# Cosine attention: the two key halves of the second queries' weights added on GpSimd, and the denominator matmuls over 256 columns a head

## What was changed

GpSimd adds, for the second queries (128 to 255), the weights over the first keys and those over the last keys, and stores the sums in a new tile `both` (in room of wqkvf): two instructions of 128x512 for each half of the heads, behind one small one. The denominators of these queries are then the product with the sum alone: 128 columns instead of twice 128, with a wait on `both_done`. The numerators keep their columns; their loop is only written apart. The splitting of the tokens on GpSimd is put between the sums of the two halves.

```diff
+        both_done = sem("both_done")
+        both = wqkvf[:, 1024:].rearrange("p (h o n) -> p h o n", h=2, o=2)
...
-                for what in range(2):
-                    for k in range(TPB):
-                        for r in range(HG):
-                            h = HG * g + r
-                            w = weights3(2 * g + r // 2, r % 2, k)
-                            if what == 0:
...
-                                last = nc.tensor.matmul(bank[5][32 * r:32 * r + 32, k * P:S], ones3[:, g, :], w,
-                                                        start=(k == 0 and g == 0), stop=(k == 1 and g == HG - 1),
-                                                        skip_group_check=True)
-                    last.then_inc(num_ready, 1)
+                for k in range(TPB):
+                    for r in range(HG):
...
+                last.then_inc(num_ready, 1)
+                for part in range(TPB):
+                    if part == 1:
+                        pe.wait_ge(both_done, b.count(4, 2 * (g // 2) + 2))
+                    for r in range(HG):
+                        q = (2 * g + r // 2) % 4
+                        w = weights3(2 * g + r // 2, r % 2, 0)[:, 0:P] if part == 0 else both[:, g // 2, r % 2, q * P:(q + 1) * P]
+
+                        last = nc.tensor.matmul(bank[5][32 * r:32 * r + 32, part * P:(part + 1) * P], ones3[:, g, :], w,
+                                                start=(part == 0 and g == 0), stop=(g == HG - 1), skip_group_check=True)
+                last.then_inc(num_ready, 1)
...
-            def cosformer(b):
+            def add_halves(b, half):
+                pool.wait_ge(s3_taken, b.count(UNITS, 6 * half + 6))
+                nc.gpsimd.tensor_tensor(beat[:, 1 + half:2 + half], mhalf[:, 0:1], mhalf[:, 0:1], op=ALU.add)
+
+                wait(pool, num_ready, b.count(8, 4 * half - 4) if not b.fixed() or b.index() > 0 else 0)
+                for odd in range(2):
+                    u = 6 * half + odd
+                    nc.gpsimd.tensor_tensor(both[:, half, odd, :].rearrange("p (c q n) -> p c q n", c=2, n=P),
+                                            ET3[:, u:u + 3:2, :].rearrange("p c (q n) -> p c q n", n=S)[:, :, :, P:S],
+                                            ET3[:, u + 4, :].rearrange("p (c q n) -> p c q n", c=2, n=P),
+                                            op=ALU.add).then_inc(both_done, 1)
+
+            def cosformer(b, beside={}):
                 nxt2, prev = b.plus(2), b.plus(-1)
                 if nxt2.valid():
                     fetch_experts(nxt2)
...
+                for half in range(2):
+                    if half in beside:
+                        beside[half]()
+                    if half == 1 and nxt2.valid():
+                        split_tokens(nxt2)
+                    if b.valid():
+                        add_halves(b, half)
+                if nxt2.valid():
                     keep_sum(nxt2)
                 if prev.valid():
                     deviations(ln3_step, prev.count(6, 6), rstd3_step, TPB, prev.count(2, 0))
...
-            deviation_pre(0)
-            deviation_pre(1)
-            cosformer(last_b)
+            cosformer(last_b, {0: lambda: deviation_pre(0), 1: lambda: deviation_pre(1)})
```

More of the change, by code:

```diff
@@ L1058, in weigh3 @@
                     wait(pe, den_step, b.count(7, -6))
-                for what in range(2):
-                    for k in range(TPB):
-                        for r in range(HG):
-                            h = HG * g + r
-                            w = weights3(2 * g + r // 2, r % 2, k)
-                            if what == 0:
[L1065 to L1069, removed]
-                                last = nc.tensor.matmul(bank[5][32 * r:32 * r + 32, k * P:S], ones3[:, g, :], w,
-                                                        start=(k == 0 and g == 0), stop=(k == 1 and g == HG - 1),
-                                                        skip_group_check=True)
-                    last.then_inc(num_ready, 1)
+                for k in range(TPB):
+                    for r in range(HG):
+                        rows = slice(DH1 * (r % 2), DH1 * (r % 2 + 1))
+                        last = nc.tensor.matmul(bank[4][rows, (r // 2) * S + k * P:(r // 2 + 1) * S],
+                                                Vc[:, b.rem % 2, k, HG * g + r, :], weights3(2 * g + r // 2, r % 2, k),
+                                                start=(k == 0 and r < 2), stop=(k == 1), skip_group_check=True)
+                last.then_inc(num_ready, 1)
[8 more added lines that the diff above has]
+                last.then_inc(num_ready, 1)
             def spread3(b, v):
@@ L2123, in cosformer, with split_tokens @@
                     deviations(ln3_step, prev.count(6, 6), rstd3_step, TPB, prev.count(2, 0))
+            def split_tokens(nxt2):
+                finish_sum(nxt2)
+                wait(pool, p3_ready, nxt2.count(UNITS, -UNITS))
+                pool.wait_ge(c_copied, nxt2.count(1, 1))
+                nc.gpsimd.tensor_tensor(beat[:, 0:1], mhalf[:, 0:1], mhalf[:, 0:1], op=ALU.add)
+                at = nxt2.count(S)
+                x = XT[:, at:at + S] if nxt2.fixed() else XT[:, bass.ds(at, S)]
+                hi, lo = xt3[:, nxt2.rem % 2, 0, :], xt3[:, nxt2.rem % 2, 1, :]
+                nc.gpsimd.tensor_copy(hi, x).then_inc(xt3_done, 1)
+                pool.wait_ge(xt3_done, nxt2.count(2, 1))
+                nc.gpsimd.tensor_tensor(beat[:, 0:1], mhalf[:, 0:1], mhalf[:, 0:1], op=ALU.add)
+                nc.gpsimd.tensor_tensor(lo, x, hi.bitcast(F32), op=ALU.subtract).then_inc(xt3_done, 1)
             cosformer(Batch(-1, 2))
```

## The computation

```python
Qc, Qs = relu(Q) * cosw, relu(Q) * sinw
Kc, Ks = relu(K) * cosw, relu(K) * sinw
def step(carry, inp):                 # over the 256 tokens, causal
    S_cos, S_sin, z_cos, z_sin = carry
    ...
    num = einsum('bhi,bhij->bhj', qc, S_cos) + einsum('bhi,bhij->bhj', qs, S_sin)
    den = sum(qc * z_cos + qs * z_sin, axis=-1)
    den = maximum(den, 1e-06)[..., None]
    return (..., num / den)
out = out.reshape(B, T, H * dh) @ Wo + bo
```

## The kernel as it stood

| what | before |
|---|---|
| median of 3 runs | 1180.06 us |
| the profiled execution: its time / its span | 1181.08 / 1179.2 us |
| mean granted TensorE clock, as a share of full | 0.946 |
| busy over the span: PE / PEld / DVE / ACT / POOL | 91% / 68% / 61% / 37% / 38% |
| PE busy, 640 to 1060 us, a 30 us stretch | 28.04 to 30.00 us |
| POOL busy, in the same stretches | 2.63 to 7.80 us |
| numerator matmuls (L1066), share of the chain that ended last | 8% |
| denominator matmuls (L1071), share of the chain that ended last | 4% |
| denominator matmuls (L1071), count and first to last start | 1024, 621.2 to 1106.6 us |

### One profiled run, no edit

The page is one execution under the profiler, slowest core; times in us unless marked ns, Lnnn a source line. Parts: engine busy times, 40 slices in busy tenths (PEclk is TensorE's granted clock), DMA queues, the critical chain, the costliest instruction groups (busy, mean ns, idle before and its releaser), DMA issues.

```text
span 1179.2 us, 27131 instructions
## 1 busy us (share of the span) xinstructions
PE 1070.0 (91%) x9568; PEld 799.7 (68%) x9568; DVE 716.8 (61%) x1742; ACT 432.4 (37%) x919; POOL 450.4 (38%) x881
## 2 busy tenths in 40 slices
PE   3678888887989999999979999999999999998996
PEld 2345555554669788888766777777777777775775
DVE  2668898885176344444345666666666666666753
ACT  1155666665342223232443222222232323320364
POOL 3156777766461444533142222221222222201364
PEclk7679999998679999999989999999999999998999
DMA  4766334441320211122200000000000000000001
GB/s 110 155 139 134 85 82 86 79 86 54 79 72 1 81 53 53 52 54 51 97 19 10 10 10 11 11 12 4 8 11 11 11 11 10 10 2 1 1 28 45
DMA packets 56708, 54.21 MB, mean 46 GB/s; under 512 B 8255, under 2 KB 47551, under 8 KB 56583
## 3 DMA queue, kind: packets, MB, share of 16 engines
q1 hardware_dynamic: 46074, 38.95, 13.9%
q0 software_dynamic: 4320, 8.86, 3.1%
q10 hardware_dynamic: 6192, 4.74, 1.6%
HBM read 36.96 MB, written 15.56 MB: 45 GB/s over the span
## 4 chain that ended last, share of the span: by engine, by line
PE 77%; DVE 10%; DMA 5%; issue 4%; ACT 2%; POOL 1%; SPq 0%; DVEq 0%; ACTq 0%; POOLq 0%
PE bank L1021 9%; PE bank L1043 9%; PE bank L1066 8%; PE bank L957 6%; PE bank L1093 5%; PE bank L1028 5%; PE bank L1071 4%; PE bank L934 4%; DVE nm L1226 4%; PE bank L723 3%; PE bank L944 3%; PE bank L1140 2%; PE bank L1150 2%; DMA maxscr<-nmt 2%; PE bank L932 2%
## 5 line engine op out<-in xcount | busy, mean ns | idle before, releaser
L1532 DVE TENSOR_TENSOR ET<-bank,dtab 128x512 f32<-128x512 f32 x192 | 128.3, 683 | 93.4 <-PE bank L1043 93.0
L1226 DVE TENSOR_REDUCE nm<-bank 128x2 f32<-128x512 f32 (+1 forms) x192 | 123.2, 683 | 50.0 <-PE bank L684 49.1
L1721 ACT ACTIVATE ET<-bank 128x512 f32<-128x512 f32 x192 | 110.3, 597 | 93.8 <-PE bank L703 92.4
L1021 PE MATMUL bank<-xt,wqkv 128*128 128x256 f32 x768 | 122.9, 302 | 11.3 <-POOL xt L2120 5.2
L1021 PEld LDWEIGHTS bank<-xt,wqkv 128*128 128x128 f32 x768 | 101.3, 196 | 36.0 <-issue 18.9
L1857 ACT ACTIVATE arenaB<-bank 128x512 f32<-128x512 f32 x62 | 37.1, 598 | 226.1 <-PE bank L1071 181.6
L1043 PE MATMUL bank<-arenaA 64*128 64x128 f32 (+1 forms) x1024 | 113.4, 352 | 5.6 <-DVE ET L1532 5.6
L2057 POOL DMA_INDIRECT spare<-x,idx x71 | 67.4, 949 | 114.2 <-PE bank L922 93.2
L1066 PE MATMUL bank<-ET,arenaC 128*64 128x256 f32 (+1 forms) x1024 | 99.5, 338 | 0.0
L1043 PEld LDWEIGHTS bank<-arenaA 64*128 64x128 f32 x1024 | 77.2, 191 | 29.2 <-issue 13.8
L1868 ACT ACTIVATE arenaA<-bank,bq 128x256 f32<-128x256 f32 x128 | 60.8, 475 | 97.2 <-PE bank L1021 97.2
(11 more groups left out here) (223 smaller groups left out, 2202.2 us busy)
## 6 DMA issues: line engine op xcount, KB each, us to landing
scr<-arenaC SPq DMA_DIRECT2D x16, 384.0 KB, 3.0
arenaA<-scr SPq DMA_DIRECT2D x32, 192.0 KB
y<-spare SPq DMA_DIRECT2D x71, 64.0 KB
arenaA<-scr SPq DMA_DIRECT2D x32, 128.0 KB
w<-in_w ACTq DMA_DIRECT2D x16, 256.0 KB, 5.1
arenaC<-in_xT SPq DMA_DIRECT2D x16, 128.0 KB, 2.8
arenaA<-scr SPq DMA_DIRECT2D x32, 64.0 KB
x<-X SPq DMA_DIRECT2D x4, 512.0 KB, 5.4
```

Source lines behind the costliest of these rows:

```text
L1021: last = nc.tensor.matmul(ps[:, k * S:(k + 1) * S], wqkv[v][:, k, j * P:(j + 1) * P], x[:, u, :], start=(n == 0), stop=(n == 2))
L1226: nc.vector.tensor_reduce(out, bank[2 + i % 2][:, :].rearrange("p (h k) -> p h k", k=keys), axis=AX.X, op=ALU.max, negate=True).then_inc(m ...
L1532: nc.vector.tensor_tensor(ET3[:, j, :].rearrange("p (h q) -> p h q", h=shape[1]), bank[2 + j % 2][:, :].rearrange("p (h q) -> p h q", h=sh ...
L1721: nc.scalar.activation(ET[:, 3 * g + u, :], bank[i % 2][:, :], ACT.Exp, scale=DK0 ** -0.5).then_inc(exp_done, 1)
```

## On the chip

The edit hardly moved the run time (+0.34%).

| | before | after |
|---|---|---|
| median of 20 runs each | 1182.22 us (1172.24 to 1186.14) | 1184.91 us (1180.57 to 1190.60) |
| ratio after / before | | 1.0034, 95% interval 1.0018 to 1.0049 |
| span of the profiled execution | 1179.2 us | 1184.3 us |
| PE, share of the chain that ended last | 77% | 65% |
| DVE, share of that chain | 10% | 17% |

The change makes the kernel 0.3% slower, and it was forecast to make it about 10 us faster. The spans of two single executions don't measure this: the first output projection of the stage starts anywhere from 656.33 to 665.40 us in the seven executions profiled here. The last row of the table is the distance between the output projections of neighbouring sequences, from their first starts in the timeline: 659.47, 690.05, 720.63 and 751.21 us before, 662.96, 694.01, 724.96 and 756.26 us after.

What follows compares the result with a forecast made beforehand. The prediction took TensorE to bound the kernel: 0.15 us saved in each of 64 denominator groups, 9.6 us, with no new wait, gave 1170.5 us, 8 times in 10 between 1164 and 1180.

Steps and rivals of the forecast that it cites:

- TensorE is the pace: In the changed stage, TensorE is busy in all 30 us of nearly every stretch; waits run from one of its groups to the next.
- The size of that gain: Denominator groups on TensorE: 0.22 us a group at best, 0.15 us taken for each of 64 groups, 9.6 us.
- The scores that the forecast leaned on: TensorE's score matmuls: eight instructions over 256 columns 1.06 us, sixteen over 128 columns 1.09 us, read as 2 ns more a load.
- GpSimd has the room: Four additions a sequence at about 1.26 us each fit on GpSimd, busy for under 8 us in a stretch of 30.
- The forecast's own times: Half 0's sums there at about 931.5 us, TensorE's group asking for them starts at 932.67 us: about 1.3 us to spare.
- So I expect no new wait. Nothing else on the chain moves: On the chain of waits through TensorE, the added sums cause no new wait and only the denominator groups change.
- The strongest way to the other side: GpSimd additions 1.5 us slower beside VectorE, TensorE standing once in each of 16 sequences: about 1197 us; slower by over 1%, 0.09.

## Afterwards

### Why the prediction was wrong

The main cause: the two additions that GpSimd makes for the first half of the heads fall in the same stretch as VectorE's steps from denominators to reciprocals, and VectorE's instructions that copy within SBUF or have two operands there wait until the addition under way ends. A copy from SBUF to SBUF takes 0.69 us for 0.23 us, the subtraction behind it 1.27 us for 0.35 us, and TensorE, which sets the time, stands for about 0.9 us in front of the matmuls that use the reciprocals, 15 times, 13.6 us in all. With those two additions alone cut from 512 columns to one, the kernel took 1167.3 us beside 1183.6 us before, ratio 0.987; with them whole it took 1184.9 us beside 1182.2 us.

Point by point:

- TensorE is the pace and a shorter denominator group shortens the kernel: right. With all sums cut to one column, so that only the shorter groups are left, the kernel gained 1.04%, 12.3 us.
- The size of that gain, 0.15 us a group because sixteen weight loads would hold it at about 0.66 us: too small. The groups fell from 0.79 us to 0.57 us, and 0.62 us where VectorE waits for the end, 0.83 us for four and 13 us for 16 sequences. The eight loads in front of the first product and the eight in front of the second are busy for 0.16 and 0.24 us after the change, 0.40 us in place of 0.59 us. The same sixteen loads took less time with fewer columns beside them, so that their busy time before was no floor. The scores that the forecast leaned on say the same: eight loads more over the same streaming cost 1.09 us for 1.06 us, 4 ns a load.
- GpSimd has the room, and the sums for the first half of the heads come in time: right. An addition took 1.27 us (forecast 1.26 us), and TensorE had no wait for the sums. (The forecast's own times, 932.67 less 931.5 us, leave 1.2 us to spare, not 1.3 us.)
- "So I expect no new wait. Nothing else on the chain moves": this is the step that failed. TensorE got 15 new waits for the reciprocals, 13.6 us. Room was judged by GpSimd's own idle time and by when its results are needed. What its instructions do to VectorE was not asked.
- The strongest way to the other side had the two engines meet, but with the wrong one held up: it slowed GpSimd by 1.5 us an addition. GpSimd kept its time, and VectorE was held. That VectorE was busy for only about 20 us in each stretch of 30 us before was no help, because the instructions that were held lie on its way to TensorE.

The balance is clearest for one sequence, by the distance from one output projection to the next: 30.58 us before, 29.80 us with all sums cut to one column, 31.10 us with the change. The shorter groups bring 0.78 us and the sums cost 1.30 us. About 0.9 us of the cost is TensorE's wait in front of the matmuls with the reciprocals; the rest isn't broken down. In whole kernels: with the sums made but TensorE's matmuls left as before, the kernel took 1195.9 us, 14.5 us more than before by the ratio (1.0123, 6 to 23 us by its interval). Less the gain of 12.3 us that leaves 2 us; measured is 0.34%, 4 us.

Sixteen times the 0.52 us of one sequence would be 8 us, more than was measured. In the profiled executions the distances from the first output projection to the fifteenth add up to 435.06 us before and 437.11 us after, only 2.1 us more, because two of them went the other way: 34.16 and 34.32 us before, 33.13 and 33.09 us after. In both of these TensorE stands idle for 1.8 to 2.0 us with either kernel. Before the change the granted clock fell behind it, after the change it didn't (PE, PEld, DVE, ACT and POOL busy, granted clock, DMA share, GB/s; first before, then after):

```profile
910.00:940.00 30.00, 28.04 (x256) 20.36 (x255) 17.59 (x44) 8.54 (x20) 6.40 (x12) 0.94 0.04 11
```

```profile
910.00:940.00 30.00, 27.19 (x273) 21.08 (x271) 20.57 (x46) 8.96 (x21) 13.20 (x21) 1.00 0.05 12
```

Each kernel was profiled once, so whether this difference of the clock belongs to the change or to luck stays open.

How VectorE is held is shown by two more runs. With the sums put behind the reciprocals, the reciprocals had their old times and the next two-operand instructions took 2.23 us instead of 0.61 us for two; the kernel took 1196.6 us, ratio 1.015. With each sum in four pieces of 128 columns, GpSimd was busy for longer (3.51 us for 2.50 us) and the subtraction took 0.44 us; the kernel took 1180.6 us, ratio 0.999. So it is not a shared rate: an instruction waits for the end of the one addition that it meets. Not every VectorE instruction does: the reciprocal, with one operand, ran beside the sums in its 0.94 us.

The Trainium skill says the same, on the page "SBUF — State Buffer", section "SBUF: two separate sides": GpSimd and VectorE share one pair of ports, "an exclusive lock, not a bandwidth split", which a VectorE instruction needs when it runs in a two-port mode or has two inputs in SBUF (then against a GpSimd instruction that reads SBUF, as the additions do), and whoever starts first keeps it for the whole instruction. The traces here agree: 1.27 us for 0.35 us with two inputs, 0.69 us for 0.23 us for the copy, each ending within 0.15 us after an addition.

What stays open: whether another order of VectorE's instructions would let both the reciprocals and the expert additions miss the sums was not tried.

### What to carry to other kernels

Before work is given to an engine with idle time, lay its instructions over the timeline of the engine that it shares memory ports with, and look for instructions there with two SBUF operands or a copy within SBUF that the pacing engine waits for. An idle GpSimd is free only in the stretches in which VectorE has no such instruction on the path, and a long GpSimd instruction can hold each one that meets it for most of its own length (0.92 us for an addition of 1.27 us here). When a placement must be kept, shorter pieces cut the single delay (1.27 to 0.44 us) but lengthen the stretch that is exposed (2.50 to 3.51 us). Moving the work elsewhere only helps if nothing of that kind stands there: behind the reciprocals the sums met the expert additions, and the kernel took 1196.6 us.

### What the runs showed of the hardware

- A VectorE instruction that is held up appears in the trace as a long one, not as idle time: the subtraction is 350 ns at the least and 1271 ns at the most after the change, 350 to 354 ns before. A group's mean (809 ns) hides that one half is untouched and the other takes almost four times as long; the minimum and maximum show it.
- The hold seems to work both ways. In the change GpSimd's copy of 256 columns behind the sums (L2105) took a mean of 591 ns in place of 393 ns before, and 392 ns with the sums cut to one column; in the timeline it stands beside the held bias addition (L1576):

```profile
885.16 2.50 POOL L2114 TENSOR_TENSOR wqkvf<-ET 128x512 f32<-128x512 f32 x2
...
887.00 0.94 DVE L1576 TENSOR_TENSOR yres<-yres,bo 128x256 f32<-128x256 f32 x1
...
887.61 0.59 POOL L2105 COPY X<-xn 128x256 f32 x1
```

- Four float32 products of 32 columns of weights beside each other, 128 moving columns each, cost 0.285 us of TensorE's chain (0.57 us for eight), 0.22 us less a group than with 256 columns in half of them.
- The granted clock fell behind some idle times of TensorE and not behind others of the same length. With the sums behind the reciprocals a wait of 1.74 us was followed by four microseconds at 0.50 to 0.75, at the lower level of 1.2 GHz for most of them, and such a fall came behind four of thirteen waits of 1.73 to 1.89 us. Idle times of 1.81 and 1.96 us before the change were followed by a fall, those of 1.83 and 1.82 us after it were not. The waits of 0.9 us in the change left the clock at 1.00 in every stretch of 30 us. What decides between the cases no run here shows.
